# Pair loop of a perceiver layer: odd scores laced with context transposes by row half, two VectorE pieces moved

**Trace summary.** How to read it: one execution, slowest core, us unless ns; L and a number is a source line. 1 busy time by engine, 2 the same in 40 slices (tenths; PEclk the granted TensorE clock), 3 DMA queues, 4 the chain that set the end, 5 groups by cost and what they waited for, 6 DMA issues and landing times. The chain is left out here.

```text
span 649.9 us, 23455 instructions
## 1 busy us (share of the span) xinstructions
PE 599.7 (92%) x9051; PEld 516.6 (79%) x9051; DVE 520.3 (80%) x1576; ACT 420.8 (65%) x1144; POOL 284.7 (44%) x581
## 2 busy tenths in 40 slices
PE   4989999999999999999985899879999999999996
PEld 3769999999999999999974797757777777777774
DVE  5746888888888888888875877479999999999973
ACT  4748988888898888889873646335544445545432
POOL 4314535454443545444344241234454565555523
PEclk9999999999999999999997899979999999999999
DMA  8422112212211221221100000000000000000000
GB/s 233 144 68 55 52 45 60 58 38 59 59 40 48 61 57 37 59 60 36 27 12 18 2 1 2 1 1 11 9 11 10 10 18 11 9 11 9 11 18 16
DMA packets 46635, 24.09 MB, mean 37 GB/s; under 512 B 20860, under 2 KB 46016, under 8 KB 46528
## 3 DMA queue, kind: packets, MB, share of 16 engines
q1 hardware_dynamic: 46464, 22.62, 13.0%
q0 software_dynamic: 64, 0.00, 0.0%
HBM read 20.51 MB, written 2.10 MB: 35 GB/s over the span
## 5 line engine op out<-in xcount | busy, mean ns | idle before, releaser
L729 ACT ACTIVATE PR<-SC,neg_max 128x257 f32<-128x257 f32 x256 | 128.2, 511 | 0.0
L769 DVE TENSOR_SCALAR_CACHE_REDUCE SC<-pb 128x257 f32<-128x257 f32 x256 | 98.0, 421 | 18.5 <-PE pb L861 18.5
L861 PE MATMUL pb<-KR,QB 64*128 64x258 f32 x768 | 81.7, 305 | 2.0 <-PEq L307 0.5
L660 POOL COPY PL<-PR 128x4 f32<-128x4 f32 x64 | 12.8, 201 | 153.8 <-ACT PR L729 153.7
L775 DVE COPY PTs<-pb 128x512 f32<-128x512 f32 x64 | 43.9, 686 | 28.4 <-PE pb L874 28.4
L861 PEld LDWEIGHTS pb<-KR,QB 64*128 64x128 f32 x768 | 59.4, 188 | 4.8 <-issue 4.4
L874 PE MATMUL pb<-ident,PR 64*128 64x64 f32 x1024 | 57.1, 226 | 4.0 <-ACT PTs L736 1.4
L1534 ACT ACTIVATE weighted<-pb,gw 128x256 f32<-128x256 f32 x64 | 26.8, 472 | 51.9 <-PE pb L963 51.9
L180 DVE SCALAR_TENSOR_TENSOR KR<-pb,bk,KR 128x512 fp32r<-128x512 f32 x64 | 47.7, 747 | 9.9 <-ACT KR L170 9.9
L963 PE MATMUL pb<-W2h,HTh 128*128 128x512 f32 x128 | 55.2, 432 | 0.3 <-ACT weighted L1534 0.2
L233 PE MATMUL pb<-KVh,TR 64*128 64x256 f32 x512 | 55.5, 293 | 0.0
(11 more groups left out here) (247 smaller groups left out, 1870.0 us busy)
## 6 DMA issues: line engine op xcount, KB each, us to landing
CXl<-in_ctx_dram SPq DMA_DIRECT2D x64, 128.0 KB, 2.6
CXh<-in_ctx_dram SPq DMA_DIRECT2D x64, 64.0 KB, 2.7
X<-in_x_dram SPq DMA_DIRECT2D x4, 512.0 KB, 4.2
OT<-in_L_ffn_w_dram SPq DMA_DIRECT2D x16, 128.0 KB, 2.1
out_dram<-X SPq DMA_DIRECT2D x16, 128.0 KB, 1.7
QT<-n_L_ffn_w_shared_in_dram SPq DMA_DIRECT2D x1, 512.0 KB, 7.2
QT<-in_L_ffn_w_shared_dram SPq DMA_DIRECT2D x1, 512.0 KB, 7.5
wqraw<-in_L_xattn_Wq_dram SPq DMA_DIRECT2D x1, 256.0 KB, 4.2
```

The costliest lines, as they stand in the source:

```text
L729: nc.scalar.activation(PR[k][:, g, :], SC[k][:, g, :], ACT.Exp, bias=neg_max[k][:, g:g + 1], scale=-1.0, accum_out=sums[par][:, g, k:k + 1 ...
L769: nc.vector.tensor_scalar(SC[k][:, g, :], psS[r][:, 0:S], -CLAMP, CLAMP, ALU.max, ALU.min, accum_out=neg_max[k][:, g:g + 1]).then_inc(clip ...
L861: last = nc.tensor.matmul(psS[h][:, 0:SP_], q, KR[k][ROWS[h], c, kb, x, :], start=m == 0, stop=m == 2)
```

**Timings so far.**

- median of 3 runs: 652.14 us (650.69 to 652.75)
- profiled execution, own time: 651.69 us
- its span: 649.9 us
- PE (TensorE) busy: 599.7 us, 92%
- PEld (weight loads) busy: 516.6 us, 79%
- DVE (VectorE) busy: 520.3 us, 80%
- ACT (ScalarE) busy: 420.8 us, 65%
- clip, L769, DVE: 256 of 421 ns, idle before 18.5 us, for PE L861
- weights copy, L775, DVE: 64 of 686 ns, idle before 28.4 us, for PE L874
- low keys, L180, DVE: 64 of 747 ns, idle before 9.9 us, for ACT L170
- second matmul of weights, L884, PE: 2048 of 222 ns, idle before 7.8 us, for DVE L775

**Computes.**

```python
# x: (64, 32, 256), ctx: (64, 257, 192), 16 heads of 16 channels
q = (layernorm(x) @ Wq + bq)              # per head
k = (ctx @ Wk + bk); v = (ctx @ Wv + bv)
attn = clip(einsum('bhqd,bhkd->bhqk', q, k) * 16 ** -0.5, -10000, 10000)
attn = softmax(attn, axis=-1)
x = x + einsum('bhqk,bhkd->bqhd', attn, v).reshape(B, 32, 256) @ Wo + bo
...  # self-attention, experts
```

**Change tried.** On VectorE the scaling of a finished group (`finish_scale`) moves from the odd step of the following group to the first place behind a clip in the even step after that one, and the copy of the odd weights moves ahead of the first half of the low keys. On TensorE, the odd item's first scores no longer stand as a block between the two row halves of the context transposes: each row half of the scores is issued with the transposes of the other row half, matmul by matmul.

```diff
@@ VectorE, step
                         clip(a, 0, 0)
+                        if j == 0 and after(i, 1):
+                            finish_scale(i - 2)
                         if j == 1 and after(i, 0):
                             finish_odd(i - 1)
...
                             reciprocals(p - 1, 1 - j, i)
+                        if after(p, 0):
+                            weights(a - 1, 1)
                         if before(p, NP - 1):
                             keys_lo(dve, p + 1, 1 - j, 0)
-                        if after(p, 0):
-                            weights(a - 1, 1)
                         clip(a + 1, 1, 0)
...
-                        if j == 1 and after(i, 0):
+                        if j == 1 and i == NG - 1:
                             finish_scale(i - 1)
                         clip(a + 1, 1, 1)
@@ TensorE
+                    def scores_beside_low(b, x, n, k, c, h, tn, loads):
+
+                        if h == 0:
+                            pe.wait_ge(k_lo, n * 2 + c + 1)
+                            pe.wait_ge(q_ready, b + 1)
+                            reach(pe, clipped, (b * 2 + c) * 2 - 1)
+                            pe.wait_ge(ctx_in[k], loads)
+                            reach(pe, t_lo, tn * 2)
+                        else:
+                            reach(pe, clipped, (b * 2 + c) * 2)
+                            pe.wait_ge(t_crossed, tn * 2 + 1)
+                        g = 1 - h
+                        tiles = [(y, t) for y in range(2) for t in range(KT)]
+                        for m, (qa, kb) in enumerate(PASSES):
+                            q = QB[x][ROWS[h], qa, c, :, :].rearrange("p h q -> p (h q)")
+                            mm = nc.tensor.matmul(psS[h][:, 0:SP_], q, KR[k][ROWS[h], c, kb, x, :], start=m == 0, stop=m == 2)
+                            if m == 2 and h == 1:
+                                mm.then_inc(s_done, 1)
+                            for y, t in tiles[m:m + 1] if m < 2 else tiles[2:]:
+                                o = (y * KT + t) * P + 64 * g
+                                last = nc.tensor.transpose(psT[:, o:o + 64], CXl[k][ROWS[g], y, t, :], ident[ROWS[g], ROWS[g]])
+                        last.then_inc(t_crossed if h == 0 else t_done, 1)
@@ TensorE, step
                             transpose_weights(a - 1, 1, 0)
                         if before(p, NP - 2):
-                            transpose_low(pe, p + 2, j, i * LOADS + 2 * LOADS, 0)
+                            scores_beside_low(a + 1, 1, p, j, 0, 0, p + 2, i * LOADS + 2 * LOADS)
                         if after(p, 0):
                             transpose_weights(a - 1, 1, 1)
-                        scores(a + 1, 1, p, j, 0)
                         if before(p, NP - 2):
-                            transpose_low(pe, p + 2, j, i * LOADS + 2 * LOADS, 1)
+                            scores_beside_low(a + 1, 1, p, j, 0, 1, p + 2, i * LOADS + 2 * LOADS)
+                        else:
+                            scores(a + 1, 1, p, j, 0)
```

**Predicted.** TensorE was taken as busy nearly without a break, about 9.4 us per one-pair step. Later high transposes (+5.8 us) and the moved scaling (-2.3 us) summed to +3.5 us, rounded down to 655 us, range 647 to 660.

**Effect.** Run time went up by 1.1%.

The changed kernel took 659.08 us (median of 4 runs, 658.06 to 659.89) beside 651.7 us of the kernel before (4 runs): a ratio of 1.0106, 95% interval 1.0078 to 1.0133. It is slower by 1.1%. The profiled execution took 658.06 us, with a span of 656.3 us against 649.9 us.

The account below looks back on a forecast made before the run.

Parts of the forecast that it names:

- The mechanism: In the pair loop, VectorE's row from copy to context write starts and ends later, so TensorE's high transposes begin 0.2 us later.
- both terms of the sum: Over the loop: +5.8 us for later high transposes in 29 steps, and -2.3 us for the moved scaling in 15 odd steps.
- the lace: On TensorE, scores interleaved with the context transposes by row half; claimed to save some 0.25 us.
- The wait of 0.25 us for the copy: TensorE's regular wait before the second weighing, for VectorE's copy of the odd weights; that weighing could start some 0.3 us earlier.
- the slack ahead of the transposes: Between the end of VectorE's context write and TensorE's high transposes; put at only about 0.1 us.
- The price of that hold: At TensorE's high transposes, which begin 0.2 us later than before; +5.8 us over 29 steps.
- The moved scaling: On VectorE, the group's scaling leaves its place ahead of two clips; 0.15 us in each of 15 odd steps, -2.3 us.

**Why the prediction came out as it did.**

The forecast was slower, 655 us in a range of 647 to 660. The kernel became slower, 659.08 us, inside the range. The mechanism was right; both terms of the sum were too small by about half or more, on opposite sides, and a loss ahead of the loop's steady part was not foreseen. That the two sizes were missed by 4.2 and 3.6 us and nearly cancel is luck, and it is why the forecast lies only 4 us below the measured time.

The main cause of the measured outcome: VectorE copies the odd weights ahead of the low keys, in a step in which the lace makes those weights come later. Copy, keys, two clips and the context write then stand in one row without a gap, and that row starts some 1.4 us behind the odd weights' first transposes, where with the keys first it started 0.95 us behind them. TensorE's high transposes wait for the end of that row, 7.3 us in 25 steps for the matmuls, or 12.4 us as seen on their weight loads. It takes both: with the scaling moved and nothing else the kernel took 647.13 us, with the scaling and the copy moved 647.94, with the scaling moved and the lace in, but the old order of keys and copy, 650.29, and with all three 659.08. With both, but the low keys taken out of the row to behind the context write, it took 652.68 us.

- The wait of 0.25 us for the copy goes, and the step is held again at the high transposes, 0.2 us later than before. This was right in place and size: they start 4.05 us behind the odd weights' first transposes instead of 3.84. The parts of it were off and made up for each other: VectorE's row starts 0.4 us later and not 0.2, but it takes 2.64 us instead of 2.73 and uses up 0.1 us of the slack ahead of the transposes.
- The price of that hold was put at +5.8 us over 29 steps, which was too small. Beside the kernel with the scaling moved the step grew by 9.66 - 9.30 = 0.36 us, 10 us in 28 steps. About 0.1 us of the rest comes behind the wait: from the high transposes to the next odd weights 5.55 to 5.58 us pass, where it was 5.48 in a step that held no scaling. After the wait the first two transposes go 0.11 to 0.12 us apart (before: 0.05 to 0.06), which is about half of it; where the other half goes isn't known.
- The moved scaling was to give back 0.15 us in 15 odd steps, 2.3 us, which was too small. Moving it alone gave 5.9 us. The price was estimated from one step, at 211.46 us, where the scaling took 0.42 us and the step was about 0.2 us longer than one without it; in eleven of fourteen steps it took 0.63 us, beside a cast of GpSimd's, and the step was 0.39 us longer. The row read was one of the three short ones.
- The lace should save TensorE some 0.25 us a step, which was wrong in sign. From the odd weights' first transposes to the first weighing 1.54 us passed before (206.73 to 208.27) and 1.69 us after (211.88 to 213.57); in most steps it was 1.53 to 1.58 and 1.69 to 1.77. The matmuls do run beside the transposes: the first laced half takes 0.31 us. But each half begins late, 0.41 us behind the first weights transposes and 0.39 us behind the start of the bulk of the second, where eight transposes take 0.26. The first half now stands close behind two things that it needs: in nearly all steps it starts 0.21 to 0.22 us behind VectorE's third clip of the even scores and 0.09 to 0.13 us behind GpSimd's queries. Which of the two holds it isn't settled; in one step the queries were there 0.46 us ahead, and the half started no earlier. The second waits for the first half's transposes, as the old code did, but with fewer matmuls between them. That these waits are the whole of the loss is read from the rows, and was not tried by itself. In the changed kernel the wait at the high transposes hides this loss; with the old order on VectorE the old wait for the copy does.
- Not foreseen were 2.3 us in the first two steps. TensorE idled 3.18 us for a context load, where it had idled 2.31, and took it up 0.5 us later (47.04 against 46.50 us). Behind that the granted clock was at its lower level for longer: 0.50 (1.2 GHz) from 47 to 53 us and 0.85 from 53 to 55, where the kernel before had 0.59 and 0.56 from 47 to 51 and 1.00 (2.4 GHz) from 51 us on; the laced first step also held waits of its own, as that of 0.17 us at 48.19. Why the load came later isn't known; the two other kernels with the lace took it up late too (47.33 and 47.60 us), those without at 46.26 and 46.85. Nor is all of the 2.3 us shown to be the change's: these are single executions, and with the scaling moved alone, without the lace, the clock was also at 0.50 from 46 to 52 us and the same context write came 1.0 us later than in the kernel before.

**What to carry to other kernels.**

When a change takes a wait away, look for the next wait downstream and its slack before counting the gain: here 0.1 us of slack stood behind a wait of 0.25 us, and the freed time was spent there. An in-order engine should first do what is ready: putting the piece that waits for another engine ahead of one whose inputs are there turns idle time into a late row, and two changes that cost 0.8 and 3.2 us alone, beside the kernel with the scaling moved, cost 12 together. Price a moved piece by the spread of its group, not by one row.

**What the runs showed of the hardware.**

A VectorE operation with two inputs in SBUF, the scaling, took longer beside GpSimd. The scaling (128x256) took 0.63 us in 11 of 14 steps of the loop before, in each of which GpSimd's cast had begun 0.05 us ahead of it, and 0.42 to 0.43 us in the three where the cast began later; in those three GpSimd's small copy, which began 0.11 to 0.13 us behind the scaling, took 0.35 to 0.37 us instead of 0.19. The Trainium skill says in "SBUF — State Buffer", section "Who interferes with whom", that such an instruction contends with a GpSimd instruction that reads SBUF, and that the order of issue decides who is blocked; the trace agrees, with these numbers on both sides. A longer operation need not cost anything: moved to its new place the scaling took 0.73 to 0.75 us in three of 14 steps, beside a GpSimd multiplication that had begun 0.15 to 0.17 us ahead of it, and the steps stayed at 9.28 to 9.35 us.

A semaphore that a transpose raises seems to come only with the matmuls issued ahead of it, on the other row half too. In the first step of the changed kernel, at the lower clock:

```profile
47.42 0.31 PE L886 MATMUL pb<-ident,CXl 64*128 64x64 f32 x1
47.61 0.41 PE L881 MATMUL pb<-KR,QB 64*128 64x258 f32 x1
48.19 0.55 PE L881 MATMUL pb<-KR,QB 64*128 64x258 f32 x1 [0.17 <-PE pb L886]
```

The last transpose of the first half ends at 47.73 us; the last score matmul, which stands ahead of it in the program, started behind it and ends at 48.02. The second half, of whose waits only that for the transposes was still open (the even scores' clips had ended by 43.63), starts at 48.19, 0.46 us behind the transpose and 0.17 behind the matmul. The Trainium skill says in "TensorE: Matmul & The Clock Gate", section "Why this matters for your kernels", that concurrent matmuls complete in exact program order; the start of the waiting half agrees with it. The ends of matmuls in the profile are modelled, and no run here tried it by itself.
